# Attention in a fused transformer layer: four P tiles, values two slots behind, the last two key tiles of a group as one unit

### What is the reference?

```python
def attn(inputs, W_qk, W_v, W_out, q_scale, q_bias, k_scale, k_bias):
    qk = (inputs @ W_qk / D ** 0.5).reshape(b, l, HEADS, 2 * DIM).transpose(0, 2, 1, 3)
    q, k = jnp.split(qk, 2, axis=-1)
    q = _layernorm(q, q_scale, q_bias)          # over the 64 of a head
    k = _layernorm(k, k_scale, k_bias)
    v = (inputs @ W_v / sqrt(D)).reshape(b, l, HEADS, DIM).transpose(0, 2, 1, 3)
    A = einsum('bhqd,bhkd->bhqk', q, k) / DIM
    exp_A = exp(A) * tril(ones)
    out = einsum('bhqk,bhkd->bhqd', exp_A / exp_A.sum(-1, keepdims=True), v)
    return merge_heads(out) @ W_out / sqrt(HEADS * DIM)

def ffn(x, w_gate, w_up, w_down):               # bitlinear: activations to 8 bits
    gate = silu(bitlinear(x, w_gate))           # per row, weights to {-1, 0, 1} times
    return bitlinear(gate * bitlinear(x, w_up), w_down)      # their mean absolute value

x = x + _layernorm(attn(_layernorm(x), ...))
x = x + _layernorm(ffn(_layernorm(x), ...))
```

### Which lines change?

1. Units: the key tiles 4g+2 and 4g+3 of a group, which have 256 and 128 query columns per head, share one unit, with 4 score matmuls into one PSUM tile, one exponential over 768 columns and one mask instruction over both diagonal blocks. A sequence has 288 units. The places of the projection rounds and weight tasks are rescaled (19/4 units apart, formerly 16/3).
2. P has four tiles, and the values of unit V-2 (formerly V-1) are issued in slot V. Where these are a group's first, they come behind the slot's projection.
3. The quantized weight tiles have three buffers (formerly two); each is stored at the next weight task, formerly the one after.
4. The first two row norms of the second sequence are computed in the out projection of the first, with moments in a tile of their own (`mvl`).
5. The chain that computes the bias of the exponential (`mbias`) from the small inputs moves from ahead of the first value projection into it.
6. The stores of x1 are issued by SyncE (formerly GpSimd); the loads of the feed-forward weights are placed differently (`w8_place`), seven of them at the first tile of the last out projection.

```diff
-UNITS = [(p, g, c) for p in range(NP) for g in range(NG) for c in range(4 * g + 4)]
+UNITS = [(p, g, c) for p in range(NP) for g in range(NG) for c in range(4 * g + 3)]
-ROUNDS = [(1 + i // NT, i % NT, 16 * i // 3) for i in range((ND - 1) * NT)]
-def first_col(g, c):
-    return 128 * max(0, c - 4 * g)
+ROUNDS = [(1 + i // NT, i % NT, 19 * i // 4) for i in range((ND - 1) * NT)]
+def blocks(g, c):
+    c0 = 128 * max(0, c - 4 * g)
+    if c0 < 256:
+        return [(c, e, c0, e * 512 + c0) for e in range(2)]
+    return [(c + i, e, 256 + 128 * i, e * 512 + 256 * i) for i in range(2) for e in range(2)]
...
-    wq8_ = lambda k: wq8[:, (k % 2) * 1024:(k % 2 + 1) * 1024]
+    wq8_ = lambda k: wq8[:, (k % 3) * 1024:(k % 3 + 1) * 1024]
-    pbuf = lambda N: pball[:, (N % 3) * 1024:(N % 3 + 1) * 1024]
+    pbuf = lambda N: pball[:, (N % 4) * 1024:(N % 4 + 1) * 1024]
+    w8_place = (0, 1, 2, 3, 9, 10, 11, 8, 4, 5, 6, 7)
...
# SyncE
+        def store_w8(k):
+            y.wait_ge(w8_v, k + 1)
+            y.dma_start(wtiles[k][2], wq8_(k).bitcast(U8).rearrange(
+                "p (n x) -> p n x", x=512)).then_inc(d_pst[k % 3], 16)
...
-                    if s == 1 and k >= 2:
-                        y.wait_ge(w8_v, k - 1)
-                        y.dma_start(wtiles[k - 2][2], wq8_(k - 2).bitcast(U8).rearrange(
-                            "p (n x) -> p n x", x=512)).then_inc(d_pst[k % 2], 16)
+                    if s == 1 and k >= 1:
+                        store_w8(k - 1)
...
+            for k in range(s * NT, (s + 1) * NT):
+                y.wait_ge(op_v, k + 1)
+                y.dma_start(s_x1[k * 128:(k + 1) * 128, :], outst(k)).then_inc(d_x1st[k % 3], 16)
+                if k % NT + 4 < NT:
+                    load_xr(k + 4)
...
# ScalarE
                 a.wait_ge(sc_t, N + 1)
-                if N >= 3:
-                    a.wait_ge(pv_t, N - 2)
-                a.activation(heads(pbuf(N))[:, :, c0:512], heads(scb(N)[:])[:, :, c0:512], AF.Exp,
+                if N >= 4:
+                    a.wait_ge(pv_t, N - 3)
+                a.activation(used(pbuf(N)), used(scb(N)[:]), AF.Exp,
                              bias=mbias, scale=1.0 / 64).then_inc(exp_a, 1)
...
-                    for i in range(4):
+                    for i in range(7):
                         load_w8(i)
-                if s == SEQ - 1 and tt == 4:
-                    for i in range(9, 12):
-                        load_w8(i)
-        for i in range(4, 9):
+        for i in range(7, 12):
             load_w8(i)
...
# VectorE
-            if k >= 2:
-                v.wait_ge(d_pst[k % 2], 16 * (k // 2))
+            if k >= 3:
+                v.wait_ge(d_pst[k % 3], 16 * (k // 3))
...
             for tt in range(NT):
+                if s == 0 and tt in (11, 13):
+                    ln_stats(1, (tt - 11) // 2)
                 op_stats(s, tt)
+                if s == 0 and tt in (11, 13):
+                    ln_norm(1, (tt - 11) // 2)
...
# TensorE, scores; values takes its blocks in the same way
-            for e in range(2):
+            for kt, e, c0, o in blocks(g, c):
                 b = e * 64
-                m = mm(scb(N)[:, e * 512 + c0:(e + 1) * 512],
-                       qk(p // 2)[b:b + 64, k0 + c * 128:k0 + (c + 1) * 128],
+                m = mm(scb(N)[:, o:o + 512 - c0],
+                       qk(p // 2)[b:b + 64, k0 + kt * 128:k0 + (kt + 1) * 128],
                        qk(p // 2)[b:b + 64, q0 + g * 512 + c0:q0 + (g + 1) * 512],
                        True, True, tp=(b, 0))
...
# TensorE, the start
-        t.wait_ge(pro_v, 1)
-        mm(pT[0:1, 0:1], cst[0:4, 0:1], onesb[0:4, 0:1], True, True).then_inc(pro_t, 1)
         for s in range(SEQ):
-            if s == 0:
-                t.wait_ge(pro_v, 2)
-                mm(pT[:, 1:2], onesb[0:1, :], cst[0:1, 1:2], True, True).then_inc(pro_t, 1)
-                t.wait_ge(mb_v, 1)
...
+                if s == 0 and tt == 3:
+                    t.wait_ge(pro_v, 1)
+                    mm(pU[0:1, 0:1], cst[0:4, 0:1], onesb[0:4, 0:1], True, True).then_inc(pro_t, 1)
+                if s == 0 and tt == 6:
+                    t.wait_ge(pro_v, 2)
+                    mm(pU[:, 1:2], onesb[0:1, :], cst[0:1, 1:2], True, True).then_inc(pro_t, 1)
+            if s == 0:
+                t.wait_ge(mb_v, 1)
...
# TensorE, attention
-            for V in range(NU + 1):
+            for V in range(NU + 2):
+                late = V >= 2 and UNITS[V - 2][2] == 0
                 if V + 2 < NU:
                     scores(s, V + 2)
-                if V:
-                    values(s, V - 1)
+                if V >= 2 and not late:
+                    values(s, V - 2)
                 for part in range(4):
                     if V - part in round_at:
                         project(s, *round_at[V - part], range(2 * part, 2 * part + 2))
+                if late:
+                    values(s, V - 2)
...
# GpSimd
+                    if c == 4 * g_ + 2:
+                        pd = pbuf(N).rearrange("p (e j x) -> p e j x", e=2, j=2)[:, :, :, 0:128]
+                        seen = tri[:].unsqueeze(1).unsqueeze(1).broadcast_to([128, 2, 2, 128])
...
-                if tt:
-                    k = s * NT + tt - 1
-                    g.wait_ge(op_v, k + 1)
-                    g.dma_start(s_x1[k * 128:(k + 1) * 128, :], outst(k)).then_inc(d_x1st[k % 3], 16)
```

More of the change, by code:

```diff
@@ L107, in build @@
     wqk_even = at("wqk_even", 4096, BF16, W0 + 82432)
-    pball = at("pball", 3072, BF16, W0 + 90624)
-    U0 = W0 + 98304
+    pball = at("pball", 4096, BF16, W0 + 90624)
+    U0 = W0 + 98816
     obt = at("obt", 16384, BF16, U0)
@@ L124, in build @@
     wi16 = at("wi16", 1024, I16, U0 + 94208)
[L125 to L128, removed]
+    wq8 = at("wq8", 3072, F8, U0 + 96256)
+    lntb = at("lntb", 2048, BF16, U0 + 99328)
+    zb = at("zb", 1024, BF16, U0 + 103424)
+    sqj_ = at("sqj", 1024, BF16, U0 + 105472)
     x1b = at("x1b", 4096, F32, U0 + 77824)
@@ L173, in build @@
     wused_v, w8_v, scal_v, d_scal = S("wused_v"), S("w8_v"), S("scal_v"), S("d_scal")
-    d_pst = [S("d_pst%d" % i) for i in range(2)]
+    d_pst = [S("d_pst%d" % i) for i in range(3)]
     d_w8 = [S("d_w8%d" % i) for i in range(12)]
@@ L221, in build @@
     round_at = {b: (d, r) for d, r, b in ROUNDS}
-    group_end = [c == 4 * g + 3 for p, g, c in UNITS]
+    group_end = [c == 4 * g + 2 for p, g, c in UNITS]
     diagonal = [c >= 4 * g for p, g, c in UNITS]
@@ L226, in build @@
     rno = lambda s, d, r: (s * ND + d) * NT + r
-    grid = [16 * i // 3 for i in range(60)]
+    grid = [19 * i // 4 for i in range(60)]
     extra = [i for i in range(48) if i % 2 == 0 or i % 12 == 11] + list(range(48, 58))
@@ L301, in sync_program @@
                             load_piece(m)
-            else:
-                for i, n in enumerate((96, 80, 80)):
-                    y.wait_ge(d_x1st[i], n)
+                for i, src in enumerate((qs_in, qb_in, ks_in, kb_in)):
+                    y.dma_start(small4[i:i + 1, :], src).then_inc(d_small, 16)
+                    y.dma_start(cols[0:64, i:i + 1], src.transpose([1, 0])).then_inc(d_small, 16)
+                    y.dma_start(cols[64:128, i:i + 1], src.transpose([1, 0])).then_inc(d_small, 16)
+            else:
                 y.wait_ge(op_t, NT)
@@ L317, in sync_program @@
                 if tt + 2 in ptile:
+                    if s and ptile[tt + 2] == 4:
+                        for i, n in enumerate((96, 80, 80)):
+                            y.wait_ge(d_x1st[i], n)
                     load_piece(s * 16 + ptile[tt + 2])
@@ L338, in sync_program @@
                         load_xr(s * NT + i)
-                if V and group_end[V - 1] and UNITS[V - 1][0] == NP - 1:
-                    g = UNITS[V - 1][1]
+                if V >= 2 and group_end[V - 2] and UNITS[V - 2][0] == NP - 1:
+                    g = UNITS[V - 2][1]
                     if g == 0:
@@ L354, in sync_program @@
             else:
[L355 to L358, removed]
+                store_w8(95)
                 y.wait_ge(d_x1st[0], 16)
                 y.dma_start(x1_(0), s_x1[0:128, :]).then_inc(d_x1[0], 16)
[L362 to L365, removed]
+            for k in range(s * NT, (s + 1) * NT):
[3 more added lines that the diff above has]
+                    load_xr(k + 4)
         for i, n in enumerate((176, 176, 160)):
@@ L438, in act_program @@
                 if s == SEQ - 1 and tt == 0:
-                    a.wait_ge(d_pst[0], 16 * 48)
-                    a.wait_ge(d_pst[1], 16 * 48)
-                    for i in range(4):
+                    for i in range(3):
+                        a.wait_ge(d_pst[i], 16 * 32)
+                    for i in range(7):
                         load_w8(i)
-                if s == SEQ - 1 and tt == 4:
-                    for i in range(9, 12):
-                        load_w8(i)
-        for i in range(4, 9):
+        for i in range(7, 12):
             load_w8(i)
```

(51 more changed lines are left out.)

44 lines of the change are left out of this document (25 added, 19 removed).

### Where does the old version spend its time?

How to read it: one execution, slowest core, us unless ns; L and a number is a source line. 1 busy time by engine, 2 the same in 40 slices (tenths; PEclk the granted TensorE clock), 3 DMA queues, 4 the chain that set the end, 5 groups by cost and what they waited for, 6 DMA issues and landing times.

```text
span 2780.8 us, 42153 instructions; the slowest of 8 cores (2767.5 to 2780.8 us)
## 1 busy us (share of the span) xinstructions
PE 2340.6 (84%) x13826; PEld 1028.7 (37%) x13826; DVE 1673.2 (60%) x2997; ACT 927.5 (33%) x1091; POOL 604.1 (22%) x605
## 2 busy tenths in 40 slices
PE   4677777786876767766669999999999999999997
PEld 1233233342332323233224444444444444444443
DVE  4666667537766666653646656656656656656654
ACT  1167778742246657664211111111111111111110
POOL 3444444324444444421300000000000000000000
PEclk9899889668888889855979999999999999999999
DMA  7655555687555555556841222222222222222211
GB/s 164 152 150 140 156 131 155 177 184 231 151 127 141 160 153 141 148 176 161 293 135 39 65 53 53 65 54 54 65 54 54 65 52 55 65 50 58 65 39 45
DMA packets 389820, 311.06 MB, mean 112 GB/s; under 512 B 315368, under 2 KB 335848, under 8 KB 388072
## 3 DMA queue, kind: packets, MB, share of 16 engines
q1 hardware_dynamic: 379816, 272.71, 38.6%
q0 software_dynamic: 8064, 23.07, 3.0%
q10 hardware_dynamic: 1728, 12.58, 1.4%
HBM read 192.94 MB, written 46.14 MB: 86 GB/s over the span
## 4 chain that ended last, share of the span: by engine, by line
PE 46%; DVE 20%; issue 11%; DMA 9%; POOL 6%; ACT 4%; SPq 3%; DVEq 1%; POOLq 0%; ACTq 0%
PE pS L817 22%; PE pU L817 20%; DMA s_w<-wq 5%; PE pT L817 4%; POOL statq L957 3%; DVE tf L661 3%; ACT pball L422 3%; DMA s_x<-outst 2%; DVE yb L699 1%; SPq L280 1%; DVE zb L518 1%; DVE mvx L639 1%; DVE statq L511 1%; POOL pball L1001 1%; POOL mv L957 1%
## 5 line engine op out<-in xcount | busy, mean ns | idle before, releaser
L817 PE MATMUL pS<-w,xqT 128*128 128x512 fp8e4 x4096 | 898.1, 380 | 48.4 <-DMA xqT<-xqb 35.0
L422 ACT ACTIVATE pball<-pS,cols 128x1024 bf16<-128x1024 f32 (+3 forms) x640 | 611.1, 986 | 212.1 <-PE pU L817 208.8
L817 PEld LDWEIGHTS pS<-w,xqT 128*128 128x128 bf16 x4096 | 399.3, 98 | 542.3 <-issue 68.9
L453 ACT ACTIVATE slb<-pS,cols 128x512 f32<-128x512 f32 x256 | 175.9, 687 | 1138.7 <-PE pS L817 1138.7
L661 DVE SCALAR_TENSOR_TENSOR tf<-pS,cols,slb 128x512 f32<-128x512 f32 x256 | 192.0, 750 | 447.8 <-ACT slb L453 436.9
L817 PE MATMUL pU<-w,tqT 128*128 128x512 fp8e4 x2048 | 448.8, 380 | 7.9 <-DMA tqT<-tqb 7.9
L817 PE MATMUL pU<-vall,pball 128*128 128x65 bf16 x4352 | 286.9, 211 | 132.4 <-POOL pball L1001 87.0
L957 POOL TENSOR_TENSOR mv<-mv,nhalf 128x1 f32<-128x1 f32 x96 | 75.0, 782 | 1235.9 <-DVE mv L695 1059.7
L957 POOL TENSOR_TENSOR statq<-statq,nhalf 128x8 f32<-128x8 f32 x128 | 246.2, 1924 | 303.8 <-DVE statq L513 295.4
L817 PEld LDWEIGHTS pU<-vall,pball 128*128 128x128 bf16 x4352 | 199.9, 107 | 302.5 <-issue 288.9
L817 PEld LDWEIGHTS pU<-w,tqT 128*128 128x128 bf16 x2048 | 200.6, 98 | 251.0 <-issue 10.5
(11 more groups left out here) (104 smaller groups left out, 1694.1 us busy)
## 6 DMA issues: line engine op xcount, KB each, us to landing
wst<-wg SPq DMA_DIRECT2D x64, 512.0 KB, 4.4
wst<-wu SPq DMA_DIRECT2D x64, 512.0 KB, 4.4
wst<-wd SPq DMA_DIRECT2D x64, 512.0 KB, 4.7
xin<-x_in SPq DMA_DIRECT2D x32, 512.0 KB, 4.4
pw<-wqk SPq DMA_DIRECT2D x32, 512.0 KB, 4.8
xres<-x_in SPq DMA_DIRECT2D x32, 512.0 KB, 7.2
s_x<-outst POOLq DMA_DIRECT2D x32, 512.0 KB, 6.7
x1b<-s_x SPq DMA_DIRECT2D x32, 512.0 KB, 4.0
```

The source lines that it names most:

```text
L422: a.activation(heads(pbuf(N))[:, :, c0:512], heads(scb(N)[:])[:, :, c0:512], AF.Exp, bias=mbias, scale=1.0 / 64).then_inc(exp_a, 1)
L453: a.activation(slb[:, (n % 2) * 512:(n % 2 + 1) * 512], gub(n)[:, 0:512], AF.Silu, scale=sgate(t)).then_inc(si_a, 1)
L817: return t.matmul(out_ap, lhsT, rhs, start=start, stop=stop, tile_position=tp, skip_group_check=True)
```

### What were the times without the change?

| | before |
|---|---|
| median of 3 runs | 2789.11 us (2784.39 to 2901.09) |
| the profiled execution | 2782.54 us |
| its span, slowest core | 2780.8 us (cores 2767.5 to 2780.8) |
| PE (TensorE) busy | 2340.6 us, 84% |
| DVE (VectorE) busy | 1673.2 us, 60% |
| ACT (ScalarE) busy | 927.5 us, 33% |
| POOL (GpSimd) busy | 604.1 us, 22% |
| mean granted TensorE clock of the cores | 0.907 to 0.913 |

### What was expected?

Attention was taken as bound by hand-overs, with no engine full. Masks 70, pU 25, merging 25, norm 20 and start 10 sum to 150 us, 2,789 - 150 = 2,639; predicted 2,640 us, 8 in 10 between 2,590 and 2,710.

### Did it help?

New time over old: 0.9514, so faster.

The changed kernel takes 2650.88 us (median of 4 runs, 2649.11 to 2753.57) where the kernel before took 2786.75 us on the same occasion: a ratio of 0.9514, 95% interval 0.9495 to 0.9532, or 136 us less.

What follows compares the result with a forecast made beforehand.

Steps and rivals of the forecast that it cites:

- masks: In attention, values two slots behind and four P tiles remove 70 of 84 us that TensorE waits for GpSimd's masks.
- the evacuation of pU: In attention, later first values of a group and three quantized-weight buffers save 25 of TensorE's 44 us waiting for pU.
- merging: In attention, merging the last two key tiles leaves 288 of 320 units; 0.4 us each x 64 saves 25 us.
- the norm between the sequences: Between the sequences, the second norm begun early removes most of the 20.1 us wait for ln1a, counted as 20 us.
- the start: At the kernel's start, moving the chain of small constants saves some 10 of 17.5 us.
- the three buffers: In attention, three quantized-weight buffers instead of two bring VectorE sooner to pU's evacuation; priced within that 25 us.
- the move of the stores: Stores moved to SyncE, outside attention, were taken as worth nothing.
- The strongest way to the other side: SyncE's queue holds back transposes, granted clock stays at 0.77 to 0.84, projections come late; kernel ends at about 2,810 us.

### Why the total was right and its terms were not

The forecast was 2,640 us with a range of 2,590 to 2,710; measured were 2650.88 us, a ratio of 0.9514 (0.9495 to 0.9532). 150 us were forecast and 136 came, but the terms behind the sum were 70 for masks, 25 for the evacuation of pU, 25 for merging, 20 for the norm between the sequences and 10 for the start.

**The main cause.** The largest part of the gain is that VectorE no longer waits for stores of the quantized weights in the second attention, because each tile is stored one weight task earlier. With the old store (two buffers, stored at the second task) put back alone, the changed kernel took 2721.19 us, 70 us more, all of it in the second attention (487.5 us against 418.3; the first 400.0 against 399.4). With only the third buffer taken away and the store left early it took 2654.25 us, 3 us more, so the earlier store is enough; whether a third buffer would have been enough with the later store was not run. With the store part alone (three buffers, early store) the kernel before took 2732.43 us, 52 us less. The mechanism is in the rows: formerly the store of tile k-2 was issued in the slot of task k, and one slot later VectorE wanted that buffer for tile k. A store takes 4.1 us at the median from issue to landing, as the answer for the tensor `s_w` of the kernel before has it:

```profile
DMA to landing us min/median/max: 1.7/4.1/8.5
```

So VectorE, which runs its program in order, stood 138.4 us of the second attention waiting, before 72 of 96 tiles. What it does next, evacuation of pU and the norm of the projections, came late, and TensorE waited there: with the old store put back its waits for `obt` were 37.7 us for 12.8, for the normed projections 16.8 for 0.8. Issued a task earlier the store is mostly done when VectorE comes, and VectorE's wait is 12.6 us. The Trainium skill, page "DMA: Bandwidth & Descriptors", section "Rules for kernel authors", says for transfers in general: issue early, do compute, wait on the semaphore late. The trace agrees, 138.4 us of waits against 12.6.

The 93 us of the second attention add up on TensorE: its waits fell from 154.8 to 91.6 us and its busy time from 356 to 325. Some 20 of the 93 lie behind the last matmul of a projection, where it runs at the lower clock: that tail took 106 us before (1201 to 1307) and 86 now (1088 to 1174).

**Where the sum failed: the store.** The prediction named the three buffers in half a sentence, as a help for the evacuation of pU, and priced that help, together with the later place of a group's first values, by the wait of TensorE for pU alone: 25 of 44 us. That wait did fall by 25 us, 44.0 to 18.6. But an engine that stands still 138 us in order delays everything behind it, and the part was worth 52 to 70 us. The line was there to be read: VectorE looked only 60% busy (300 of 511 us in the second attention), and 138 of the other 211 us were one wait. A comparison of the two attentions pointed at it: the same attention took 511 us where weights are stored and 439 where they are only summed.

**Masks and the slack of P: half of what was forecast.** 70 us were forecast of four P tiles and values two slots behind, out of 84 us of waits for masks. Alone on the kernel before, this part gave 30 us (2754.38 us): 25 in the first attention, 5 in the second, where the waits for masks fell from 55.0 to 29.9 us but those for the evacuation of pU rose from 34.6 to 50.0. With three P tiles and values one slot behind put back alone, the changed kernel took about 51 us more, with 20 us of uncertainty (43 by the fastest runs). In the second attention the slack is worth little while VectorE is held by stores. That it is worth more once VectorE is free is likely from the two differences, 30 and 43 to 51 us, but they lie within the uncertainty. The waits for masks did not vanish either; 18.1 and 24.3 us are left, probably since a mask stands in GpSimd's own order behind roots of 1.9 us (`statq`) and centring of weights. That is argued from its program and durations; no run took those away.

**Merging: right.** 25 us were forecast of the last two key tiles as one unit; with them as units of their own the changed kernel took 2675.24 us, 24 us more, 15.5 and 11.7 us in the attentions.

**The norm between the sequences: nothing instead of 20 us.** Two row norms of the second sequence were moved into the out projection of the first, to remove the wait for `ln1a`. TensorE waited 20.1 us for `ln1a` before and 20.0 us after, and the stretch got 3.1 us longer. The norm was done at 615.6 us, 7 us ahead of the out projection's last matmul, as meant. But the same change put the x1 stores on SyncE, ahead of the transposes in its queue, and the last store waits for the last of 16 output tiles: the transposes were issued at 638.5 us, 16 us after they could have been. I had taken the move of the stores as nothing. With the stores back on GpSimd the transposes were issued at 629.3 us, the moment that the out projection ended on that core, yet the value projection still waited 14.2 us, now for ScalarE to empty the last PSUM tile. The stretch took 84.8 us for 90.6 on the cores traced, and the kernel's time did not change beyond its interval. The 20 us could not be had: the value projection also waits until the last output tile has left PSUM, and in the kernel before that was 11.5 us after the out projection's last matmul (662.4 to 673.9), so a norm that was ready would have saved 8.6 of the 20.1 us at most. Two more side effects worked against it, neither of them run by itself. Each of the two early norms held up VectorE and with it ScalarE, which read the output tiles 6.4 us apart there instead of 3.8. And SyncE came to its first x1 store late, at 576.6 us (the tile was ready at 564.0), and ScalarE waited 14.8 us for an output buffer where it had waited 5.9 before and waited 8.1 with the stores back on GpSimd. TensorE's waits for output tiles within the out projection were 7.0 us before, 11.3 after and 10.6 with the stores back, so most of the increase isn't from the stores. The Trainium skill, page "DMA: Bandwidth & Descriptors", section "Anatomy of one DMA — SWDGE (gpsimd) path", states that a DMA's semaphore wait is served on the issuing sequencer before dispatch. The two timelines agree for SyncE: the transposes were issued at 638.5 us behind the stores and at 629.3 us without them.

**The start: 3 us instead of 10.** The chain of small constants was moved out of the start. TensorE had waited 17.5 us for them, but behind them stood the transposed norm: the first value matmul began at 34.6 us before and at 33.9 us after. The first norm was ready at 9.0 us for 24.0, but the transpose issued at 15.0 us landed only at 33.9. From SyncE's timeline of the changed kernel (start us, duration us, what):

```profile
15.04 17.21 SPq L275 DMA_TRANSPOSE ln1a<-lntb  x2
```

In the stretch up to the first value matmul the mean busy share of the DMA engines was 0.90 before and 0.95 after (0 to 34.6 and 0 to 33.9 us), with x, the first weights and the value weights loading. The transfers seem to set the start; no run moved them, so this is read from the traces and not tested.

**The strongest way to the other side**, SyncE's queue holding back the transposes until the kernel ends at 2,810 us, happened only between the sequences. In the attentions SyncE waits a task earlier for the clipped tile and held back nothing that shows: TensorE's wait for `qkodd` in the second was 6.8 us before and is 5.2. The granted clock rose with fewer gaps, from 0.84 to 0.86 in the first attention and 0.77 to 0.84 in the second; TensorE's busy time in the second fell from 356 to 325 us at the same 3196 matmuls. This part of the gain came along with the fewer waits; no run separates the two.

The total was close by luck, because errors of opposite sign met: some 30 us too much outside attention and 20 to 40 too much for masks, against a store part that was sized at less than half.

### What carries over to other kernels?

Where an engine is "60% busy", ask for its own longest wait as well as for that of the engine on the path: an in-order engine that stands waiting for a store passes this on at each place where others need it, and one such place is not its price. Before adding a buffer look at when its transfer is issued; here one weight task earlier gave 67 us with two buffers, and a third buffer on top of that 3. A wait that is taken away uncovers the one behind it, so list all conditions of the instruction that waits (its input, its output tile, the queue of its DMA) before counting the wait as gained, and look at what a DMA moved to another engine's queue now stands in front of. Work moved into a stage to be early is paid there: look whether its engine sets that stage's pace.

### What did the runs show of the hardware that was not expected?

- A DMA transpose issued into a busy start took 18.8 us to the first matmul that needed it (15.04 to 33.85 us), and about 4 us between the sequences (638.46 to 642.52 us).
- Where no projections are left, at the end of each attention, the granted clock is the lower of the two levels, 1.2 GHz, in both kernels (0.50 at 500 to 550 us in the changed one, 0.51 at 550 to 600 us before). TensorE was busy 43.5 of the 50 us in the first of these, and up to the last projection the granted clock was 0.96 (152.5 to 468 us of the changed kernel).
